# Layer 2 of a two-layer graph attention kernel: a third mask buffer, masks made one unit ahead, and shifts stored one unit sooner

### Which function is being tuned?

```python
def rgat_conv(x, W, q, k, b, src, dst, etype, heads, out_ch, n_nodes):
    xr = jnp.einsum('nd,rdf->rnf', x, W)          # 3 relations
    oi, oj = xr[etype, dst], xr[etype, src]
    alpha = leaky_relu(oi @ q + oj @ k, 0.2)
    m = segment_max(alpha, dst)                   # per target node
    e = exp(alpha - m[dst])
    z = segment_sum(e, dst)
    a = e / (z[dst] + 1e-16)
    out = segment_sum(a[:, :, None] * oj.reshape(-1, heads, out_ch), dst)
    return out + b
# x: 1250 x 768, 40000 edges, 3 types
h = elu(rgat_conv(x, W1, q1, k1, b1, ..., heads=4))
out = rgat_conv(h, W2, q2, k2, b2, ..., heads=1)
x = layernorm(x + out)
```

### What does the change do?

- A third mask buffer lies in the tile of `b2`; `b2` is loaded only after the last maximum, and its first reader waits for it.
- ScalarE makes the masks of unit u+1 behind the copy of unit u, instead of the masks of unit u in front of it.
- Transposes and reductions of the maxima come three per unit from unit 52 on, not two; the shifts are computed in VectorE's unit 55, transposed in front of unit 57, and stored by SyncE in front of unit 57's own store. Before: VectorE's unit 56, in front of unit 58, and behind unit 58's store.

```diff
-        cneg2 = [misc[:, F:F + NP // 2].bitcast(BF16), cut(AT_ROW, NP // 2).bitcast(BF16)]
+        cneg2 = [misc[:, F:F + NP // 2].bitcast(BF16), cut(AT_ROW, NP // 2).bitcast(BF16), b2b[:, 0:NP // 2].bitcast(BF16)]
+        NM2 = len(cneg2)
...
-        MK2_AT, AB2_AT = 52, 58
+        MK2_AT, MK2_N, AB2_AT = 52, 3, 57
...
-            for t, a in ((b1b, b1), (b2b, b2)):
-                sp.dma_start(t[:, :], a.rearrange("(a f) -> a f", a=1).broadcast_to([P, F])).then_inc(S["bias_in"], 16)
+            sp.dma_start(b1b[:, :], b1.rearrange("(a f) -> a f", a=1).broadcast_to([P, F])).then_inc(S["bias_in"], 16)
...
             for u, (b, t) in enumerate(UNITS):
+                if u == AB2_AT:
+                    ab_store(L2)
+                    for r in range(R):
+                        load_ab2(0, r)
                 sp.wait_ge(S["t_evac"], RS + u + 1)
...
-                if u == AB2_AT:
-                    ab_store(L2)
-                    for r in range(R):
-                        load_ab2(0, r)
+            sp.wait_ge(S["mk2_step"], RS)
+            sp.dma_start(b2b[:, :], b2.rearrange("(a f) -> a f", a=1).broadcast_to([P, F])).then_inc(S["bias_in"], 16)
             for s in FIRST[6:]:
                 load_x2(s)
...
             def mask2(i):
                 t, r = i // R, i % R
-                if i >= 2:
-                    act.wait_ge(S["mk2_step"], i - 1)
-                nc.scalar.activation(cneg2[i % 2], Ct[:, r * NT + t, :], copy, bias=-BIG, scale=2 * BIG).then_inc(S["mk2_mask"], 1)
+                if i >= NM2:
+                    act.wait_ge(S["mk2_step"], i - NM2 + 1)
+                nc.scalar.activation(cneg2[i % NM2], Ct[:, r * NT + t, :], copy, bias=-BIG, scale=2 * BIG).then_inc(S["mk2_mask"], 1)
...
             for u in range(2, NU):
-                if u in MAX2:
-                    for i in range(masks, MAX2[u]):
-                        mask2(i)
-                        masks = i + 1
                 unit_out(u)
...
+                if u + 1 in MAX2:
+                    for i in range(masks, MAX2[u + 1]):
+                        mask2(i)
+                        masks = i + 1
                 if u == AB2_AT - 1:
                     ab_rows(L2)
...
             for u in range(NU):
...
-                for t in range(2 * (u - MK2_AT), 2 * (u - MK2_AT) + 2):
+                for t in range(MK2_N * (u - MK2_AT), MK2_N * (u - MK2_AT + 1)):
                     if 0 <= t < NT:
                         mk2_transpose(t)
...
-            dve.wait_ge(S["bias_in"], 32)
+            dve.wait_ge(S["bias_in"], 16)
...
-                if MK2_AT - 1 <= u < MK2_AT - 1 + NT // 2:
-                    for t in range(2):
-                        reduce2(2 * (u - MK2_AT + 1) + t)
-                if u == MK2_AT - 1 + NT // 2:
+                for t in range(MK2_N * (u + 1 - MK2_AT), MK2_N * (u + 2 - MK2_AT)):
+                    if 0 <= t < NT:
+                        reduce2(t)
+                if u == AB2_AT - 2:
                     shifts(L2)
...
+                if m == 0:
+                    dve.wait_ge(S["bias_in"], 32)
                 dve.wait_ge(xres_in[m % NXR], 16 * (m // NXR + 1))
                 V.tensor_tensor(o, o, b2b[0:k, :], ALU.add).then_inc(S["xb_ready"], 1)
```

More of the change, by code:

```diff
@@ L1355, in maximum2 @@
                 if t == 0:
-                    last = V.tensor_scalar(Mk2[:, r, :], cneg2[i % 2], k, None, ALU.min)
+                    last = V.tensor_scalar(Mk2[:, r, :], cneg2[i % NM2], k, None, ALU.min)
                 else:
                     dve.wait_ge(S["mk2_step"], i - R + 1)
-                    last = V.scalar_tensor_tensor(Mk2[:, r, 0:N], cneg2[i % 2][:, 0:N], k, Mk2[:, r, 0:N], ALU.min, ALU.max)
+                    last = V.scalar_tensor_tensor(Mk2[:, r, 0:N], cneg2[i % NM2][:, 0:N], k, Mk2[:, r, 0:N], ALU.min, ALU.max)
                 last.then_inc(S["mk2_step"], 1)
```

### Where does the old version spend its time?

How to read it: one execution, slowest core, us unless ns; L and a number is a source line. 1 busy time by engine, 2 the same in 40 slices (tenths; PEclk the granted TensorE clock), 3 DMA queues, 4 the chain that set the end, 5 groups by cost and what they waited for, 6 DMA issues and landing times.

```text
span 1451.4 us, 20252 instructions
## 1 busy us (share of the span) xinstructions
PE 1319.5 (91%) x7162; PEld 1185.6 (82%) x7162; DVE 1142.5 (79%) x1875; ACT 730.4 (50%) x1243; POOL 6.5 (0%) x19
## 2 busy tenths in 40 slices
PE   1899999999943899999999999999876999999995
PEld 1798655555632899999999999999866999999994
DVE  2776999998696898998998996785754666966975
ACT  1542332101000998898997994225533445465462
POOL 1000000000000000000000000000000000000000
PEclk9885999999965899999999999999988999999998
DMA  6440001211102433332333322873357776568561
GB/s 196 169 174 0 33 34 53 102 53 55 44 22 74 140 97 97 97 97 92 97 97 92 93 61 100 268 252 138 125 185 258 226 260 209 185 220 286 172 213 44
DMA packets 85084, 189.01 MB, mean 130 GB/s; under 512 B 7659, under 2 KB 59362, under 8 KB 84998
## 3 DMA queue, kind: packets, MB, share of 16 engines
q1 hardware_dynamic: 84806, 187.39, 38.8%
q0 software_dynamic: 192, 0.45, 0.1%
HBM read 148.21 MB, written 41.53 MB: 131 GB/s over the span
## 4 chain that ended last, share of the span: by engine, by line
PE 75%; DVE 13%; ACT 4%; DMA 4%; issue 3%; SPq 0%; DVEq 0%; ACTq 0%; POOL 0%; POOLq 0%
PE ps L1083 21%; PE ps L1028 21%; PE ps L880 14%; PE ps L909 7%; PE ps L926 4%; DVE arena L1216 3%; DVE arena L1359 2%; PE ps L865 2%; DVE arena L1276 2%; PE ps L856 2%; DVE arena L1280 1%; ACT arena L663 1%; ACT arena L664 1%; PE ps L843 1%; DMA arena<-ab_d 1%
## 5 line engine op out<-in xcount | busy, mean ns | idle before, releaser
L1028 PE MATMUL ps<-arena 128*128 128x193 f32 x2400 | 398.7, 328 | 1.8 <-DVE arena L1280 1.5
L1028 PEld LDWEIGHTS ps<-arena 128*128 128x128 f32 x2400 | 394.0, 191 | 4.3 <-DVE arena L1280 3.6
L880 PE MATMUL ps<-arena,xT 128*128 128x384 f32 x720 | 243.8, 489 | 0.0
L663 ACT ACTIVATE arena<-arena,misc 128x640 f32<-128x640 f32 x240 | 196.9, 820 | 42.1 <-DVE arena L1276 23.6
L880 PEld LDWEIGHTS ps<-arena,xT 128*128 128x128 f32 x720 | 133.0, 191 | 79.8 <-issue 0.6
L664 ACT ACTIVATE arena<-arena,misc 128x640 f32<-128x640 f32 x240 | 195.5, 815 | 0.0
L1276 DVE TENSOR_TENSOR arena<-arena 128x1280 f32<-128x1280 f32 x120 | 178.4, 1486 | 19.8 <-ACT arena L664 17.2
L1280 DVE SCALAR_TENSOR_TENSOR arena<-arena,Ct 128x1280 f32<-128x1280 f32 x120 | 179.1, 1492 | 14.5 <-DVE arena L1276 9.9
L1083 PE MATMUL ps<-g_hi,x2a 128*128 128x416 f32 (+1 forms) x540 | 155.5, 357 | 12.3 <-DVE g_lo L1433 10.9
L1216 DVE SCALAR_TENSOR_TENSOR arena<-arena,misc 128x1250 f32<-128x1250 bf16 x108 | 156.7, 1514 | 0.0
L1083 PE MATMUL ps<-g_hi,x2b 128*128 128x416 f32 (+1 forms) x540 | 152.4, 352 | 0.0
(11 more groups left out here) (173 smaller groups left out, 1586.1 us busy)
## 6 DMA issues: line engine op xcount, KB each, us to landing
x2a<-xr_d SPq DMA_DIRECT2D x41, 768.0 KB, 4.5
x2b<-xr_d SPq DMA_DIRECT2D x41, 768.0 KB, 4.3
arena<-xr_d SPq DMA_DIRECT2D x120, 193.0 KB, 2.4
xr_d<-stg SPq DMA_DIRECT2D x60, 384.0 KB, 3.1
arena<-ab_d SPq DMA_DIRECT2D x12, 1280.0 KB, 6.4
arena<-in_L_gnn_W SPq DMA_DIRECT2D x6, 2304.0 KB, 8.8
xr_d<-arena SPq DMA_DIRECT2D x30, 386.0 KB, 2.7
arena<-in_L_gnn_W SPq DMA_DIRECT2D x6, 1152.0 KB, 6.2
```

The lines of the kernel that those rows point to most:

```text
L663: nc.scalar.activation(e1[t % 5][:, h, :], abr[:, r, h, :], ACT.Exp, bias=qk1t[:, t, col + R * H:col + R * H + 1])
L880: last = mm(ps[2 + 2 * (t % 2) + b][:, 0:HF], xT[:, kt, t * P:(t + 1) * P], weights(WOFF[1] + r)[:, kt, b * HF:(b + 1) * HF], start=kt == ...
L1028: last = mm(bank1(g, i)[:, o:o + HD + 1], e1[t % 5][:, h, i * P:(i + 1) * P], xring[t % NX][:, o:o + HD + 1], start=False, stop=True, skip ...
```

### How fast was the old version?

| what | value |
|---|---|
| median of 3 runs | 1451.33 us (1449.58 to 1453.5) |
| the profiled execution's own time, and its span | 1453.24 us, 1451.4 us |
| TensorE busy, mean granted clock | 1319.5 us (91%), 0.945 |
| VectorE busy | 1142.5 us (79%) |
| ScalarE busy | 730.4 us (50%) |
| a unit's upper copy (L699), its lower part (L1335) | 0.49 us, 0.56 us |
| first attention matmul of layer 2 (L1083) | 10.9 us of waiting for VectorE L1433 |
| store of the shift rows until landed | 2.75 us |

### What was expected?

The prediction took VectorE and ScalarE taking turns over two mask buffers as the first bound. 16 us from idle time and clock, less 4 for transposes, plus 3.7 from the gap gave 15.7 us: 1435.5 us, range 1431 to 1441.

### Faster or slower?

The edit saved 1.3% of the run time.

| | before | after |
|---|---|---|
| median | 1451.78 us (1449.58 to 1453.5, 4 runs) | 1433.12 us (1431.54 to 1434.1, 4 runs) |
| ratio | | 0.9871 (95% interval 0.9859 to 0.9883) |
| profiled span | 1451.4 us | 1432.3 us |
| TensorE busy, mean granted clock | 1319.5 us, 0.945 | 1313.6 us, 0.951 |
| TensorE's wait before its first attention matmul | 10.9 us | 9.6 us |

The kernel became 18.7 us faster, where the prediction's sum gave 15.7. The program has the same 7162 matmuls and 1243 ScalarE instructions as before, so TensorE's 5.9 us less of busy time is not less work.

The account below looks back on a forecast made before the run.

Parts of the forecast that it names:

- TensorE sets the pace of the units again: Unit stage: two units ask at most 5.7 us of VectorE and 6.4 us of TensorE, so TensorE sets the pace.
- Idle time removed, about 15 us: TensorE in the mask units: nearly all 13.9 us of idle time in 1040 to 1080, and 0.9 us just before, go.
- Low clock removed, about 1 us: TensorE in the mask units: about 1 us of low clock goes, part of the 16 us gain.
- Three transposes per unit cost 4 us: Late units: waits over two banks cost about 1.1 us in each of three units, some 0.8 us more in the first.
- The earlier store shortens the gap before attention by 3.7 us: Before attention: ab2 rows land about 2.4 us behind the last unit instead of 6.1, so the 10.9 us gap shrinks.
- The masks made one unit ahead behind the copy: ScalarE in the units: with three buffers, this order lets TensorE set the pace again; no separate size given.
- The strongest way to be wrong: Attention: colliding loads and stores make x2 tiles late in every step, losing the gain; about 1456 us, slower given 0.01.

### Why was the prediction right, and which of its terms were not?

**Main cause.** The time fell from 1451.8 to 1433.1 us because ScalarE hardly waits any more for the maximum that used the same one of two mask buffers: 4.3 us in all from 984 to 1069 us, and 29.3 us before. With the third buffer alone (and the later load of `b2` that it needs) the kernel took 1431.9 us against 1451.4 us, ratio 0.9865; with all of the change but only two buffers it took 1453.0 us, ratio 1.0012.

**TensorE sets the pace of the units again: right, by a wait read slightly wrong.** The prediction held three maxima and two lower halves (5.7 us on VectorE) against two units' matmuls (6.4 us on TensorE), once masks no longer wait. With two buffers a pair of units took 7.4 us in the steady stretch of the masks (units 39 to 44), with three 6.2 us (units 40 to 45 of the whole change), and ScalarE mostly waits for TensorE. The prediction had VectorE waiting for the mask. The trace of before shows it waiting for the unit's copy, which stands behind the mask in ScalarE's order:

```profile
1028.07 0.47 ACT L699 ACTIVATE stg<-ps 128x384 fp32r<-128x384 f32 x1
...
1028.57 0.56 DVE L1335 TENSOR_TENSOR stg<-ps,stg 128x384 fp32r<-128x384 f32 x1 [0.28 <-ACT stg L699]
1029.05 1.51 DVE L1359 SCALAR_TENSOR_TENSOR arena<-arena,qk2t 128x1250 f32<-128x1250 bf16 x1
```

So each turn of 3.7 us was a maximum, the mask that waited for its buffer, the copy behind that mask, the lower half, and the next maximum. That is how a wait for a mask buffer held up a PSUM bank, and so TensorE. Whether two buffers do as well with the copy truly put in front of the waiting mask was not tried.

From the copy of unit 20 to that of unit 59 it took 148.2 us before and 128.9 us with the third buffer alone:

```profile
953.31 0.49 ACT L699 ACTIVATE stg<-ps 128x384 fp32r<-128x384 f32 x1 [3.44 <-PE ps L909]
...
1101.49 0.49 ACT L699 ACTIVATE stg<-ps 128x384 fp32r<-128x384 f32 x1 [2.68 <-PE ps L909]
```

**Idle time removed, about 15 us: right. Low clock removed, about 1 us: too small.** Between 1020 and 1080 us TensorE stood idle 14.8 us before (0.9, 4.8 and 9.1 us in the three stretches of 20 us). The whole change's unit stage, from the copy of unit 20 (951.09 us) to the last matmul (1082.9 us, which is the start of attention less its 9.62 us of waiting), took 131.8 us, of which 3.2 us idle. So it was busy 128.6 us, and before it was busy 148.2 - 14.8 = 133.4 us for the same matmuls: 4.8 us of slower running went, not 1. The prediction doesn't say which rows its 1 us came from. The clock was low behind the 10.46 us wait and also between the short waits ahead of it, as these stretches of before show (us, then busy times, with the granted clock third from the end):

```profile
1040.00:1045.00 5.00, 3.42 (x19) 3.08 (x18) 4.46 (x4) 2.14 (x3) 0.00 (x0) 1.00 0.22 79
1045.00:1050.00 5.00, 4.05 (x14) 4.09 (x15) 3.35 (x3) 3.30 (x4) 0.00 (x0) 0.66 0.23 82
...
1068.00:1070.00 2.00, 0.92 (x5) 0.92 (x6) 1.49 (x2) 0.00 (x0) 0.00 (x0) 0.50 0.22 83
1070.00:1074.00 4.00, 4.00 (x15) 4.00 (x15) 1.11 (x2) 0.00 (x0) 0.00 (x0) 0.52 0.81 269
```

TensorE was busy 3.42 of 5 us, and in the next 5 us the mean clock was 0.66, part of them at 1.2 GHz and not 2.4. Busy time times what the clock lacked of 1 gives an estimate of the cost: 4.05 x 0.34 = 1.4 us ahead of the long wait, 0.92 x 0.50 + 4.00 x 0.48 = 2.4 us behind it, 3.8 of the 4.8 us. In the runs with three buffers the clock was 1.00 in both stretches of 20 us from 1040 to 1080 us, and in the whole change with two buffers 0.91 and 0.74, as before.

**Three transposes per unit cost 4 us: right in kind, a little large.** The waits were 0.91 us for the last maxima and 0.32 + 0.98 + 0.98 = 2.3 us for reductions, 3.2 us. With the third buffer but two transposes per unit, only the 0.91 us is there, and the units, from the copy of unit 20 to the last matmul, took 128.9 us against the whole change's 131.8: 2.9 us is the net price of the schedule in the units. The prediction's 1.1 us per unit (copy, lower half and one reduction to be waited out, less the transposes meanwhile) was good for two units (0.98); in the first, the wait for the maxima covered most of it.

**The earlier store shortens the gap before attention by 3.7 us: the step that failed.** It shrank from 10.9 to 9.6 us. In the whole change with two buffers it was 10.5 us, the same as with the third buffer alone and the store at its old place. The prediction took 2.75 us for the store of the shift rows, its duration when unit 58's matmuls were over. Put earlier, it comes right behind a 768 KB load and a unit's store, and took 5.93 us; the rows landed 4.8 us behind the last unit's matmuls, and not 2.4. The Trainium skill, "DMA: Bandwidth & Descriptors", section "Queues, rings and completion order", states that a DMA's semaphore increment lands only after every earlier write of that DMA engine. By that rule a small store that is issued behind a big load reports late; the traces agree, with 5.93 us behind the load and 2.1 us with the load moved behind the store. But they don't tell this rule from plain sharing of the DMA engines with the load, which would look the same here. With the load moved, the gap is 5.2 us and the kernel took 1429.7 us against 1451.4 us, ratio 0.9849, the fastest of all. That is 3.4 us under the whole change's median; both were compared with before, not timed in turns with one another.

**The masks made one unit ahead behind the copy: no change at all.** The prediction named this beside the third buffer as what frees the pace. But the end of one unit's turn and the head of the next are the same place in ScalarE's order of masks and copies, and with two buffers the new text gives the old waits. Only the depth of the ring lets ScalarE be ahead.

**What nets out.** The early-shift schedule pays 2.9 us in the units, 2.3 of them waits for reductions, and gets 0.9 to 1.3 us in the gap: the whole change (0.9871, 0.9859 to 0.9883) is not told apart from the third buffer alone (0.9865, 0.9846 to 0.9884), while with two buffers the schedule made the kernel slower by 0.12% (0.01% to 0.22%). That the sum came out within 3 us is partly luck: it gave 3.8 us too little for the clock, took 0.8 us too much off for the transposes, and gave 2.4 us too much for the gap, and these partly cancelled. In the traces the 19.1 us between the spans are: 148.2 - 131.8 = 16.4 us from the units, 1.3 us from the gap, less 0.8 us in attention (339.8 us against 339.0), and 2.2 us up to unit 20, best read as a difference between executions: the first unit's copy began anywhere from 885.3 to 888.7 us in six traces, and moving the load of `b2` alone gave a ratio of 1.0006 (0.9996 to 1.0015). Without these the traces account for 16.9 of the 18.7 us between the medians.

**The strongest way to be wrong**, x2 tiles coming late in every step of attention, did not come: the attention part took 0.8 us longer in all, and TensorE has no wait for an x2 tile in it.

### What carries over to other kernels?

When two engines take turns over a ring of two buffers, look at what the producer waits for. If it is the consumer, price a third buffer before any reordering, look at what stands behind the waiting instruction in the producer's order, and check that a reordering in the text changes an engine's instruction list at all. Price the slower clock from every stretch whose mean is below 1, short stalls too. Before moving a small store forward in a queue, read what stands in front of it: its duration where it is now is not its duration there.

### What did the runs show of the hardware that was not expected?

Stalls of 2.2 us at most (TensorE busy 3.42 of 5 us) were followed by 5 us at a mean granted clock of 0.66. A store of six rows (30 KB) took 2.75 us and 2.1 us to report behind a 384 KB store with no load right ahead of that, and 5.93 us and 6.48 us in the two kernels that issued it right behind a 768 KB load and a 384 KB store.
